# Scale lookups spread between the gathers, and an unrolled loop in a skipped branch, in a two-layer RGCN kernel

**Trace summary.** The page is one execution under the profiler, slowest core; times in us unless marked ns, Lnnn a source line. Parts: engine busy times, 40 slices in busy tenths (PEclk is TensorE's granted clock), DMA queues, the critical chain, the costliest instruction groups (busy, mean ns, idle before and its releaser), DMA issues.

```text
span 1545.0 us, 23671 instructions
## 1 busy us (share of the span) xinstructions
PE 1469.3 (95%) x9014; PEld 1445.4 (94%) x9014; DVE 1021.1 (66%) x1601; ACT 569.8 (37%) x818; POOL 634.6 (41%) x465
## 2 busy tenths in 40 slices
PE   5999998999999999989998999999999999999995
PEld 5999998989999899989988999999999999999985
DVE  6889999968777667386982045454544444449797
ACT  3222111124454434165552233333343434407551
POOL 2121112136656566763740542424242424316470
PEclk9999999999999999999999999999999999999998
DMA  4354221237777676345533665656464646616353
GB/s 163 116 185 130 75 88 36 72 127 247 227 254 238 219 232 200 110 131 159 142 113 149 211 202 165 202 162 201 160 202 160 208 155 211 196 51 186 113 150 115
DMA packets 102137, 249.66 MB, mean 162 GB/s; under 512 B 12727, under 2 KB 75878, under 8 KB 101986
## 3 DMA queue, kind: packets, MB, share of 16 engines
q0 software_dynamic: 32480, 135.65, 28.8%
q1 hardware_dynamic: 69570, 112.85, 21.8%
HBM read 204.47 MB, written 65.49 MB: 175 GB/s over the span
## 4 chain that ended last, share of the span: by engine, by line
PE 61%; DVE 22%; DMA 9%; issue 3%; POOL 3%; ACT 1%; SPq 0%; DVEq 0%; ACTq 0%; POOLq 0%
PE prod L729 48%; PE agg L756 12%; DMA raw<-y,bucket_index 5%; DVE slot_hot L1212 3%; DMA y<-y_stage 3%; DVE g_low L983 2%; DVE ranks L1167 2%; DVE ranks L1162 2%; DMA x_rows<-in_x 2%; POOL raw L476 2%; DVE keyed L1220 2%; DVE dst_hot L1213 1%; PE prod L720 1%; DVE ranks L1154 1%; DVE g_low L986 1%
## 5 line engine op out<-in xcount | busy, mean ns | idle before, releaser
L729 PE MATMUL prod<-w_high,h_high 128*128 128x384 f32 x2160 | 729.4, 338 | 2.9 <-DVE h_low L959 2.5
L729 PE MATMUL prod<-w_low,h_high 128*128 128x384 f32 x2160 | 724.2, 335 | 0.0
L729 PE MATMUL prod<-w_high,h_low 128*128 128x384 f32 x2160 | 724.1, 335 | 0.0
L476 POOL DMA_INDIRECT raw<-y,bucket_index x380 | 499.2, 1314 | 546.7 <-DVE g_low L986 313.3
L986 DVE TENSOR_TENSOR g_low<-raw,g_high 128x768 fp32r<-128x768 f32 x280 | 257.9, 955 | 326.5 <-ACT g_high L600 324.9
L729 PEld LDWEIGHTS prod<-w_high,h_high 128*128 128x128 f32 x2160 | 407.4, 189 | 3.8 <-ACT y_stage L633 2.2
L729 PEld LDWEIGHTS prod<-w_low,h_high 128*128 128x128 f32 x2160 | 407.2, 189 | 0.0
L729 PEld LDWEIGHTS prod<-w_high,h_low 128*128 128x128 f32 x2160 | 406.9, 188 | 0.0
L633 ACT ACTIVATE y_stage<-prod 128x384 f32<-128x384 f32 x280 | 137.4, 491 | 705.2 <-PE prod L729 658.5
L600 ACT ACTIVATE g_high<-raw 128x768 fp32r<-128x768 f32 x300 | 241.3, 841 | 130.4 <-PE agg L756 65.9
L756 PE MATMUL agg<-g_high,one_hot 128*128 128x384 f32 x760 | 201.8, 347 | 21.2 <-DVE g_low L986 17.8
(11 more groups left out here) (139 smaller groups left out, 773.9 us busy)
## 6 DMA issues: line engine op xcount, KB each, us to landing
y<-y_stage SPq DMA_DIRECT2D x280, 187.5 KB
w_raw<-in_w_all SPq DMA_DIRECT2D x36, 1152.0 KB, 8.5
raw<-y,bucket_index POOLq DMA_INDIRECT x380, 5.5
x_rows<-in_x SPq DMA_DIRECT2D x10, 375.0 KB
y<-in_x SPq DMA_DIRECT2D x1, 3750.0 KB, 15.0
y<-acc SPq DMA_DIRECT2D x10, 375.0 KB
acc<-in_x POOLq DMA_DIRECT2D x10, 375.0 KB, 6.4
out<-acc SPq DMA_DIRECT2D x10, 375.0 KB
```

The costliest lines, as they stand in the source:

```text
L476: pool.indirect_dma_start(raw[:, i % NRAW, :], None, y[0:written * N, :], bass.IndirectOffsetOnAxis(ap=bucket_index[:, at_column:at_column ...
L729: mm = pe.matmul(prod[:, bank, 0:HALF], left[:, k, t * P:(t + 1) * P], right[:, h, k, :], start=(k == 0 and left is h_high and right is w_ ...
```

**Timings so far.**

| | us |
|---|---|
| median of 3 runs | 1549.56 (1546.76 to 1551.23) |
| profiled execution, its own time | 1546.76 |
| its span | 1545.0 |
| TensorE matmul busy | 1469.3 (95%) |
| VectorE busy | 1021.1 (66%) |
| GpSimd busy | 634.6 (41%) |
| ScalarE busy | 569.8 (37%) |
| share of TensorE in the chain that ended last | 61% |
| mean granted TensorE clock | 0.992 of full speed |

**Reference program.**

```
def _rgcn_conv(x, src, dst, etype, W, root, b):
    x_src = x[src]
    seg = dst * num_rel + etype
    sums = jax.ops.segment_sum(x_src, seg, num_segments=num_nodes * num_rel)
    cnt = jax.ops.segment_sum(jnp.ones((src.shape[0],), dtype=x.dtype), seg, ...)
    mean = sums / jnp.maximum(cnt, 1.0)[:, None]
    mean = mean.reshape(num_nodes, num_rel, -1)
    out = jnp.einsum('nri,rio->no', mean, W)
    return out + x @ root + b

h = jax.nn.relu(_rgcn_conv(x, src, dst, edge_type, W1, root1, b1))
out = _rgcn_conv(h, src, dst, edge_type, W2, root2, b2)
return _layernorm(x + out, axis=-1)
```

**Patch.** Of the 40 lookups, the kernel before sends five behind the last gather of each of three relations and the other 25 in one run behind the first five gathers of the relation that is averaged first. The change puts five between the 20 gathers of each of four relations, and the other 20 between the 30 gathers of the averaged relation, so two behind every three gathers. The second part writes out the loops over `t` in TensorE's branch for spilled edges: ten copies of a body of 46 matmuls and transposes, and ten copies of a body of four in a loop over relations.

```
-            def gather_relation(g, r, written=R, start=0, stop=None):
-                for i in range(start, stop or tiles(g) * T):
+            def gather_relation(g, r, written=R, scales=range(0)):
+                gathers = tiles(g) * T
+                for i in range(gathers):
                     gather_tile(g, r, i, written)
+                    for n in scales[i * len(scales) // gathers:(i + 1) * len(scales) // gathers]:
+                        load_scale(n)
...
-                gather_relation(r - 1, r, r + 1)
-                if r > 3:
-                    for n in range(LOOKUPS * (r - 4), LOOKUPS * (r - 3)):
-                        load_scale(n)
+                gather_relation(r - 1, r, r + 1, range(T // 2 * (r - 3), T // 2 * (r - 2)) if r >= 3 else range(0))
             pool.wait_ge(x_copied, 16)
-            gather_relation(R - 2, 0, 1, 0, NRAW)
-            for n in range(LOOKUPS * (R - 5), T * BLOCKS):
-                load_scale(n)
-            gather_relation(R - 2, 0, 1, NRAW)
+            gather_relation(R - 2, 0, 1, range(2 * T, T * BLOCKS))
...
                     with pe.Fori(0, n) as i:
-                        with pe.Fori(0, T) as t:
+                        for t in range(T):
                             sum_bucket(i, t)
...
-                        with pe.Fori(T, NB) as key:
-                            sum_bucket(i, key)
+                        with pe.Fori(1, R) as r:
+                            for t in range(T):
+                                sum_bucket(i, r * T + t)
```

More of the change, by code:

```diff
@@ L66, in rgcn_residual_layernorm @@
     AHEAD = 2
-    LOOKUPS = 5
     assert PLAIN % NSPLIT == 0 and all(n * T % NRAW == 0 for n in TILES)
```

**After the run.** The edit cost 0.85% of the run time.

| | before | changed |
|---|---|---|
| median | 1549.91 us (1546.76 to 1551.23, 4 runs) | 1562.72 us (1555.83 to 1564.37, 4 runs) |
| span of the profiled execution | 1545.0 us | 1564.6 us |
| TensorE matmul busy | 1469.3 us | 1483.0 us |
| mean granted TensorE clock | 0.992 | 0.981 |

The changed kernel takes 1.0085 times as long, 95% interval 1.006 to 1.0109: 13 us more (9 to 17). "Slower" means here that this interval lies above 1; a mark of 2% would call the two kernels the same. Both execute as many instructions, 9014 matmuls and 465 of GpSimd among them.

What follows compares the result with a forecast made beforehand. The prediction took TensorE to bound the kernel, with the change mattering only where its in-order queue waits for gathered tiles. It summed 1549.6 - 7 + 11 + 1.5 to about 1555 us, between 1544 and 1565.

Steps and rivals of the forecast that it cites:

- loss term: Averaged relation: 17 lookups between the last 25 gathers start the last gather near 716 to 718, not 705.50; 11 us more.
- gain term: Blocks of five lookups ahead of two relations' first gathers idle TensorE; spreading them into GpSimd's idle time saves 7 us.
- branch term: TensorE's skipped branch: its longer body may make the jump cost a little twice, 1 to 2 us in all.

Runs made afterwards that it cites:

- 234: Kernel before with only the first loop over t in the skipped branch partly written out, five copies in a loop of two: 1553.12 us, ratio 1.0017.

**Why the prediction was right, with two of its three terms too small.**

**What came true.** The forecast was slower, 1555 us in a range of 1544 to 1565, out of a gain of 7 us from the early lookups, a larger loss of 11 us in the averaged relation (the one whose gathered rows are averaged before its product, 30 gathers), and a small one of 1.5 us at the skipped branch. The kernel took 1562.72 us against 1549.91, 1.0085 times as long (1.006 to 1.0109). All three terms exist with the forecast signs. That the time lies in the range is in part luck: each term measured in a kernel of its own, the three add up to 9.5 + 17.4 - 9.3, some 18 us more than before or some 1567 us, which would have been outside, and together they cost only 13.2 us.

**The main cause: lookups of GpSimd between the last 25 gathers of the averaged relation.** There are 16 of them, and a 17th behind the last gather. With 20 of the lookups spread over that relation's gathers, the early ones spread too and the branch as before, the kernel took 1557.96 us; with nothing different but these 20 sent in one run behind the relation's first five gathers it took 1540.57 us. That is 17.4 us. In the changed kernel's trace GpSimd works without a pause over 0.31 us from the sixth gather of that relation to its last, these 25 gathers start over 62.5 us instead of 44.6 us, and ScalarE's ten averages span 67.9 us instead of 50.5 us. With the 20 lookups in one run and three small memsets, which use no DMA, in each of the 17 places where a lookup had been, the kernel took 1555.72 us: 15.2 of the 17.4 us come back by GpSimd's time alone. The rest fits the memsets being shorter: a group put 1.6 us between two gathers, a lookup 1.8 us.

**The loss term was 11 us and measured 17.4 us.** The step that was off was the price of an operation of GpSimd: 42 of them at 1.3 to 1.4 us each, 55 to 59 us, from a lookup of 1.00 us and 0.30 us of issue. That is what most lookups took in their run of 25, where 22 took 0.99 or 1.00 us, but the stretch holds more gathers than lookups, and a gather is dearer. The kernel before shows it in the same 70 us (line, operation, count, busy us, mean ns, idle us before them):

```profile
L476 POOL DMA_INDIRECT raw<-y,bucket_index x30 | 36.9, 1229 | 17.5 <-DVE g_low L986 10.7 <-issue 3.7 <-DVE g_high L986 3.2
L484 POOL DMA_INDIRECT scale<-inv_table,scale_index x8 | 8.7, 1092 | 2.4 <-issue 2.4
```

With 0.30 us of issue that is 1.53 us for a gather and 1.39 us for a lookup. At these means the 24 gathers and 16 lookups ahead of the last gather take 59 us (an estimate), 14 us more than the 44.6 us of before. The changed kernel took 62.5 us, 18 more, as both had become a little dearer. Its means from 650 to 720 us, a window that takes in one lookup and one gather behind the 41 operations:

```profile
L475 POOL DMA_INDIRECT raw<-y,bucket_index x26 | 34.5, 1328 | 41.9 <-DVE g_low L983 34.9 <-issue 7.0
L483 POOL DMA_INDIRECT scale<-inv_table,scale_index x17 | 20.7, 1219 | 5.2 <-issue 5.2
```

From the first of the 25 gathers at 653.50 us to the end of the last at 717.7 us, 41 operations took 64.2 us in a row, 1.57 us each. (The last gather started at 715.97 us, about where it had been forecast, 716 to 718, but only because the relation had begun 7 us sooner.) In this stretch the granted clock was 0.93 instead of 1.00, with TensorE waiting for 14.0 us instead of 3.9; no term of the sum had that.

**The gain term was 7 us and measured 9 us.** The blocks of five lookups had starved TensorE for 3.0 us in each of two stretches of 50 us, at a clock of 0.97. With the early lookups spread and the late ones in one run, TensorE is busy for 99.71 of those 100 us, at full clock, and the kernel is 9.3 us faster than the one before. The forecast had counted 9 us, 3.0 of waits and 1.5 for the clock in each stretch, and taken off 2, as if part of the waits would stay. Here they didn't, though another trace with the early lookups spread kept one wait of 2.6 us. The interval of the 9.3 us is 5.7 to 13.0, so it can't tell 7 from 9, and the clock's part is not firm: in another trace with the same blocks of five (the loops alone written out) the first stretch had a clock of 1.00.

**The branch term was 1.5 us and measured some 5 to 9 us.** With TensorE's loops written out and nothing else changed the kernel took 1557.73 us, 1.0061 times that of before (1.0037 to 1.0084) or 9.5 us more, though the branch is never entered; on top of the spread lookups the same loops added 4.8 us (1562.72 against 1557.96 us). The guess took VectorE's pause of 5.57 us at its own skipped branch as an upper end and put TensorE near zero, because it had had no gap. But no gap only said that the jump was hidden: the load of the branch's condition starts 3.3 us ahead of the end of the last matmul before the branch. In the changed kernel the sequencer's last record ahead of the jump is at 732.8 us, and the next product starts at 736.60, 3.8 us later; the matmuls in hand covered it up to a gap of 1.33 us. A second gap of 2.59 us follows 6 us behind, and the granted clock is 0.90 and then 0.76 in the two windows of 5 us from 740 us on. From the load of the condition to the first one-hot matmuls behind the branch it takes 6.0 us more than before in layer one, and 1.7 us in layer two.

In these runs the length of the skipped code decides. With 50 matmuls and transposes in it (before) or 86 (only the short loop written out, 1549.47 us, ratio 1.0002) there is no gap. With 234 there is one gap of 1.63 and one of 1.14 us, and 3.6 us are lost between the load and those matmuls in both layers together; the time of that kernel alone, 1553.12 us or 1.0017 times that of before (0.9999 to 1.0036), is not clear of noise. With 500 it is 7.2 to 7.7 us. The page of the profile shows more code fetched: the queue of instruction DMAs has

```profile
q8 instruction: 58, 0.95, 0.2%
```

packets and MB in the changed kernel, and the same with 234, against 56 and 0.92 with 86, and 55 and 0.90 before. The Trainium skill, "Runtime: NRT & Kernel Launch", section "Instruction fetch mechanics", says that instructions are prefetched strictly in order, and that a taken branch to a place outside the fetched window waits for a DMA. The trace is in line with that rule: 3.8 us from the branch to the next product, and the idle time at their end is put down to nothing else that the profile shows. The same section puts the window at two pages of 256 instructions. By an estimate from it the 86 matmuls and transposes, with their weight loads 172 instructions, can lie within it, and the 234, some 470 instructions, can reach beyond it; that fits the gaps. The section also gives TensorE a memory of 2048 instructions, and by that figure neither 234 nor 500 would have been too far; the measured gaps speak for the smaller one. That a fetch makes the gap is argued from this, not shown: the runs show only that the gap comes with the length. Why the longest code has a second gap in layer one and not in layer two is open.

**The parts nearly add up.** The lookups alone cost 7.4 us and the loops alone 9.5 us, 16.9 in sum, and both together 13.2 us (9.3 to 16.9). In the two profiled traces the parts are -9.6 up to the first average of the averaged relation, +17.4 in that relation, +6.0 and +1.7 us at the two branches, 15.5 in all.

**What to carry to other kernels.**

Count the time of an engine that issues transfers in the stretch where it is to do more, not over the span: 41% busy overall was no reserve where 16 lookups had to fit into the 44.6 us in which the last 25 gathers had started. Small work that is needed later belongs in that engine's long pause in one run, not evenly between the transfers that others wait for; price each kind of transfer by its own mean in that stretch, and not by the commonest record of the cheaper kind. Code behind a branch that is never entered isn't free either: look for engine idle time "on issue" behind a long skipped body, and keep the body short where it appears (here at 234 matmuls and transposes, and not at 86).

**What of the hardware was not expected.**

- A jump over 234 or 500 skipped matmuls and transposes took 3.7 to 4.1 us from the sequencer's last record ahead of the branch to the next product, of which 1.0 to 1.6 us showed as idle time of TensorE; with 86 none did.
- In the changed kernel 3.9 us of idle time in two gaps came with 5 us at a granted clock of 0.90 and 5 us at 0.76, and 6.0 us were lost in all. With one gap of 1.63 us (234 skipped) the clock stayed at 1.00.
- Two kernels that differ only behind 345 us can differ by up to 3 us at that place in a single profiled execution (344.9 to 347.8 us), about a quarter of the 13.2 us under study; and one stretch that no kernel changes took 707.1 to 714.7 us.
